# Layer 1's rotary attention rearranged: own queries, value bias by matmuls, value tiles between the scores, and four smaller edits

## The chip, the cores and the metric

The kernel is one program that runs on all 8 NeuronCores of a Trainium2 chip, with no exchange between them. The batch has 4 sequences of 512 tokens; two cores share a sequence. The metric is the device time in microseconds of the slowest core. Three runs of the kernel before gave 252.34, 251.43 and 252.51 us, a median of 252.34 us.

## The reference, cut to what matters

```python
# x: (4, 512, 256) float32
x = x + L0_attn(layernorm(x))      # gated linear attention
x = x + L0_ffn(layernorm(x))       # 8 experts of width 256, weights from a router
x = x + L1_attn(layernorm(x))      # rotary attention, 16 heads of 16
x = x + L1_ffn(layernorm(x))       # 16 experts of width 176, 2 shared ones, top 4

def L1_attn(x):                    # the stage that the change touches most
    xn = rms_norm(x, rms_w)
    q = apply_rope((xn @ wq + bq).reshape(B, S, 16, 16))
    k = apply_rope((xn @ wk + bk).reshape(B, S, 16, 16))
    v = (xn @ wv + bv).reshape(B, S, 16, 16)
    scores = where(causal, einsum('bshd,bthd->bhst', q, k) / 4, -inf)
    out = einsum('bhst,bthd->bshd', softmax(scores), v)
    return out.reshape(B, S, 256) @ wo + bo + x
```

## The kernel before, in words

Each core computes layer 0 for all 512 tokens of its sequence (4 tiles of 128, `NT`). In layer 1 it needs keys and values of all 4 tiles but only produces 2 of them (`NS` = 2, 256 tokens, `TQ`): one core of a pair owns tiles 0 and 3, the other 1 and 2 (`OWN`). The program is the same on all cores, so what differs comes in with the data.

A float32 product is made of three matmuls on pairs of rounded parts, high by high, high by low, low by high (`mm3`, L69 to L73). So each weight is converted once into a high and a low part: the experts' weights stream through a ring of 8 slots, where ScalarE rounds (`high`, L158) and GpSimd subtracts (`low`, L164); other weights are split by GpSimd alone (`Pair.split`, L114 to L117).

The engines run their own programs in the order written and meet by semaphores. Matmuls on data that nobody reads, `keep_clock` (L80, 512 columns of bf16 each), are put where TensorE would wait.

*Layer 0's experts* (`experts`, called for both layers). The norm goes by halves of the tokens. Then 16 chunks of 128 hidden units: in step c TensorE makes the gate and up products of chunk c+4 and the down product of chunk c-1. The down product of the last chunk is 4 tiles of 3 matmuls, and its end counts up `used`. `added` (L790) then adds the sums from PSUM to x on VectorE in two halves, both of which wait for `used`. GpSimd's order meanwhile is: low parts of chunks 6 and 7, then rotary's weights (w, the selection matrix `sel`, and wo), then the low parts of chunks 8 to 15.

*Rotary attention* (`rotary_attention`). VectorE takes the halves through `added`, statistics, roots (L1218 to L1220) and `xr` (L1222); TensorE transposes (L1371), with 12 dummy matmuls between the steps of each half; ScalarE and VectorE make xT's high and low parts (L1122, L1228). Then TensorE projects: keys in two groups of 128 rows (even and odd members of the rotated pairs), queries in two such groups, each for all 512 tokens, and the values of 4 tiles. It waits for `xT_lo` of the second half only after the first query group's first half. VectorE multiplies by the angles (`angled`, L1249) and adds: `krot` (L1255), and for queries L1261 and L1263. The angle tables hold zeros for the tokens of other cores, and L1263 adds two tiles together so that 256 own columns are left. ScalarE rounds, VectorE subtracts (L1258, L1265).

Four groups of 4 heads follow. For each, TensorE copies the rotated keys and queries into stacks by selection matmuls (L1409, L1410), ScalarE and VectorE move the stacks out of PSUM, the queries once per head with a mask (L1140, L1272), TensorE computes scores by query (L1433) and VectorE their maxima (L1282), which are transposed and placed in the query stack. Then scores by key (L1457), exponentials (L1152) and the weighted values (L1471). For the first group the order is: wait for both rotated low parts, keys stacked, queries stacked into bank 7, VectorE scales two heads, then ScalarE two. VectorE next adds the value bias (L1330, 4 instructions), then takes the maxima. Between the first scores TensorE runs dummy matmuls and stacks group 1.

*Layer 1's experts* use the same function with 2 tiles, so a half is one tile: norm of tile 0, then that of tile 1.

## Time and profile before

| What | us |
|---|---|
| Three runs: median (lowest to highest) | 252.34 (251.43 to 252.51) |
| The profiled execution's own time | 252.16 |
| Its span, slowest core | 250.0 |
| Its span, fastest core | 247.7 |
| TensorE, matmuls busy | 230.7 (92%) |
| VectorE busy | 160.8 (64%) |
| ScalarE busy | 126.5 (51%) |
| GpSimd busy | 117.6 (47%) |

The span runs from the first instruction to the last on one core; the execution's own time holds 2.16 us around it. Dummy matmuls count as busy, and the modelled ends of pipelined matmuls overlap, so that TensorE's 92% says little about what it waits for. The rows in the section below have the start in us from the span's beginning, the duration, the engine, the line, the operation, what it writes and reads, and in brackets the idle time before it with what ended that.

### The profile page before, as it was taken

What the parts mean: (1) busy time and instruction counts of PE and PEld (TensorE: products, weight loads), DVE (VectorE), ACT (ScalarE), POOL (GpSimd) and SP (SyncE); (2) the same over time, 40 slices, a digit from 0 to 9 for tenths busy, and PEclk for the clock granted to TensorE, in tenths of its full rate; (3) what the DMA queues carried; (4) which work ended last, traced back from release to release, by engine and by line L of the source; (5) the groups of instructions that cost most, each with busy time, mean ns of one, the idle gap of its engine ahead of it and who ended that gap; (6) DMA issues with size and microseconds to landing.
All of it is one profiled execution on the core that took longest, in us unless ns stands there. A gap on an engine that the chain in (4) does not pass through costs nothing.

```text
span 250.0 us, 4614 instructions; the slowest of 8 cores (247.7 to 250.0 us)
## 1 busy us (share of the span) xinstructions
PE 230.7 (92%) x1650; PEld 185.0 (74%) x1650; DVE 160.8 (64%) x439; ACT 126.5 (51%) x251; POOL 117.6 (47%) x137
## 2 busy tenths in 40 slices
PE   7798998699999999999899999998978989999994
PEld 2587865487788888898579445564746989999983
DVE  2779777749673635356778778883385976555572
ACT  2579863243444444425351347757624547666341
POOL 7319860200997353549400358405331259998200
PEclk9799999799999999999999999999999999999998
DMA  5889000880023242427600000000029704660001
GB/s 144 265 275 305 30 3 0 272 243 3 0 63 126 67 126 66 127 63 185 195 0 0 0 3 1 0 4 1 3 67 260 242 1 125 185 191 9 3 0 42
DMA packets 10166, 23.07 MB, mean 92 GB/s; under 512 B 2080, under 2 KB 3616, under 8 KB 10016
## 3 DMA queue, kind: packets, MB, share of 16 engines
q1 hardware_dynamic: 10144, 22.79, 30.6%
q8 instruction: 13, 0.21, 0.3%
q14 instruction: 9, 0.07, 0.1%
HBM read 22.52 MB, written 0.26 MB: 91 GB/s over the span
## 4 chain that ended last, share of the span: by engine, by line
PE 71%; DVE 16%; ACT 5%; issue 3%; DMA 2%; POOL 1%; SPq 1%; DVEq 0%; ACTq 0%
PE psum L71 17%; PE psum L73 16%; PE psum L72 16%; PE psum L80 4%; PE psum L1433 3%; DMA con<-in_con 2%; PE psum L1471 2%; PE psum L1457 2%; DVE psum L1282 2%; PE psum L527 2%; DVE x_h_lo L768 1%; PE psum L1460 1%; DVE psum L778 1%; ACT a_q_stack L1140 1%; DVE x_xhat L715 1%
## 5 line engine op out<-in xcount | busy, mean ns | idle before, releaser
L164 POOL TENSOR_TENSOR ring_lo<-ring_raw,ring_hi 128x128 fp32r<-128x128 f32 (+2 forms) x96 | 83.1, 899 | 61.5 <-ACT ring_hi L158 27.8
L71 PE MATMUL psum<-x_xT_hi,ring_hi 128*128 128x256 f32 (+1 forms) x166 | 54.6, 329 | 0.8 <-POOL ring_lo L164 0.7
L72 PE MATMUL psum<-x_xT_lo,ring_hi 128*128 128x256 f32 (+1 forms) x166 | 53.8, 324 | 0.0
L73 PE MATMUL psum<-x_xT_hi,ring_lo 128*128 128x256 f32 (+1 forms) x166 | 53.8, 324 | 0.0
L744 DVE TENSOR_TENSOR x_gat<-psum,x_sil 128x256 f32<-128x256 f32 (+1 forms) x41 | 21.6, 528 | 36.2 <-PE psum L73 35.2
L664 ACT ACTIVATE x_sil<-psum 128x256 f32<-128x256 f32 (+1 forms) x41 | 19.0, 469 | 37.7 <-PE psum L73 37.7
L158 ACT ACTIVATE ring_hi<-ring_raw 128x768 fp32r<-128x768 f32 x41 | 33.9, 846 | 6.4 <-DMA ring_raw<-in_f 6.4
L71 PEld LDWEIGHTS psum<-x_xT_hi,ring_hi 128*128 128x128 f32 x166 | 31.5, 190 | 3.6 <-POOL ring_lo L164 0.9
L73 PEld LDWEIGHTS psum<-x_xT_hi,ring_lo 128*128 128x128 f32 x166 | 31.5, 190 | 2.8
L71 PE MATMUL psum<-ring_hi,x_h_hi 128*128 128x256 f32 x114 | 32.5, 285 | 0.8 <-DVE x_h_lo L768 0.7
L72 PEld LDWEIGHTS psum<-x_xT_lo,ring_hi 128*128 128x128 f32 x166 | 31.5, 190 | 2.2
L72 PE MATMUL psum<-ring_lo,x_h_hi 128*128 128x256 f32 x114 | 31.9, 280 | 0.0
L73 PE MATMUL psum<-ring_hi,x_h_lo 128*128 128x256 f32 x114 | 31.8, 279 | 0.0
L778 DVE TENSOR_TENSOR psum<-psum,x_gat 128x256 f32<-128x256 f32 (+1 forms) x38 | 20.5, 540 | 4.8 <-PE psum L871 2.9
L685 ACT ACTIVATE x_h_hi<-psum 128x256 fp32r<-128x256 f32 (+1 forms) x38 | 18.0, 474 | 10.2 <-DVE psum L778 10.2
L71 PEld LDWEIGHTS psum<-ring_hi,x_h_hi 128*128 128x128 f32 x114 | 21.4, 188 | 2.2 <-DVE x_h_lo L768 1.4
L72 PEld LDWEIGHTS psum<-ring_lo,x_h_hi 128*128 128x128 f32 x114 | 21.4, 188 | 0.5
L768 DVE TENSOR_TENSOR x_h_lo<-psum,x_h_hi 128x256 fp32r<-128x256 f32 (+1 forms) x38 | 20.1, 529 | 2.4 <-ACT x_h_hi L685 2.0
L73 PEld LDWEIGHTS psum<-ring_hi,x_h_lo 128*128 128x128 f32 x114 | 21.4, 188 | 0.0
L80 PE MATMUL psum<-conb 128*128 128x512 bf16 x80 | 20.2, 379 | 0.8 <-DVE x L790 0.8
L1282 DVE CUSTOM_DVE_ANT_0 psum<-psum,conb 128x512 f32<-128x512 f32 (+1 forms) x32 | 17.3, 579 | 2.3 <-PE psum L1433 2.3
L1152 ACT ACTIVATE a_prob<-psum 128x512 f32<-128x512 f32 x24 | 14.3, 599 | 8.0 <-PE psum L1460 7.8
(308 smaller groups left out, 404.9 us busy)
## 6 DMA issues: line engine op xcount, KB each, us to landing
ring_raw<-in_f SPq DMA_DIRECT2D x41, 384.0 KB, 4.0
l_rope<-in_rope SPq DMA_DIRECT2D x1, 1092.5 KB, 9.8
l_w_raw<-in_w SPq DMA_DIRECT2D x1, 768.0 KB, 4.3
con<-in_con SPq DMA_DIRECT2D x1, 528.5 KB, 8.1
x<-in_x SPq DMA_DIRECT2D x2, 256.0 KB, 3.4
a_w_raw<-in_w SPq DMA_DIRECT2D x1, 512.0 KB, 7.7
l_sel_raw<-in_stack SPq DMA_DIRECT2D x1, 512.0 KB, 5.9
l_wo_raw<-in_wo SPq DMA_DIRECT2D x1, 512.0 KB, 7.4
```

The costliest lines, as they stand in the source:

```text
L71: pe.matmul(out, w_hi, x_hi, start=first, stop=False, skip_group_check=True)
L72: pe.matmul(out, w_hi, x_lo, start=False, stop=False, skip_group_check=True)
L73: return pe.matmul(out, w_lo, x_hi, start=False, stop=last, skip_group_check=True)
L80: pe.matmul(unread, left, right, start=True, stop=True, skip_group_check=True)
L158: act.activation(self.of(c).hi[:, :], self.of(c).raw[:, :], ACT.Copy).then_inc(self.s["high"], 1)
L164: last = pool.tensor_tensor(self.of(c).lo[:, part], self.of(c).raw[:, part], self.of(c).hi[:, part].bitcast(f32), ALU.subtract)
L664: act.activation(sil[c % DEEP][:, :], gate_at(c), ACT.Silu).then_inc(s["silu"], 1)
L685: act.activation(h_hi[c % HB][:, :], h_of(c), ACT.Copy).then_inc(s["h_hi"], 1)
L744: dve.tensor_tensor(gat[c % NG][:, :], up_at(c), sil[c % DEEP][:, :], ALU.mult).then_inc(s["gated"], 1)
L768: dve.tensor_tensor(h_lo[c % HB][:, :], h_of(c), h_hi[c % HB][:, :].bitcast(f32), ALU.subtract).then_inc(s["h_lo"], 1)
L778: dve.tensor_tensor(h_of(c), weights, gat[c % NG][:, :], ALU.mult).then_inc(s["scaled"], 1)
L1282: last = dve.tensor_tensor_reduce(score, score, later, 1.0, -BIG, ALU.add, ALU.max, mx[:, slot, h:h + 1])
```

## The change

1. **Own queries.** The weight holds the query columns twice (`W1N` 1024 instead of 768): once for each pair of tiles, with zeros in the copy that the core doesn't own. TensorE adds both products over the own tiles' columns in one 256-column group, so tables, `angled`, qa, qb and qrot are 256 wide and L1263 is gone. All key projections come ahead of the queries.
2. **Values.** Their bias comes from two matmuls of a row of ones with the bias's parts; ScalarE copies the values out, in two instructions. The four tiles are spread: tile 0 behind the first stacked keys, tile 1 behind the stacked queries, tiles 2 and 3 between the scores, in place of dummy matmuls.
3. **Stacked queries.** Group 0's are made in two banks, so that ScalarE no longer waits for VectorE; VectorE scales two heads in one instruction.
4. **Weight split.** Chunk 8's low part goes ahead of wo's conversion, and the bias's parts are made behind it.
5. **Norms.** Fewer dummy matmuls in rotary's norm; layer 1's experts make the roots of both tiles at once, ahead of either normalised tile; in both expert stages the dummies stand after five steps and ahead of the first transpose.
6. **Half.** The last chunk's down product also signals once the first half's tiles are done, and the first half of `added` waits for that.

```diff
-W1QA, W1KA, W1V, W1N = 0, 256, 512, 768
+W1Q, W1KA, W1V, W1N = (0, 256), 512, 768, 1024
...
 # experts, vector
         moments(0)
         if by_half:
-            roots(0)
+            roots(0, tiles_of(0))
             add_second(dve, 1)
             moments(1)
+            normalised(0)
+            roots(1, tiles_of(1))
         else:
             add_second(dve, 1)
-            roots(0)
-        normalised(0)
-        if not by_half:
             moments(1)
-        roots(1)
+            roots(1, slice(0, tiles))
+            normalised(0)
         normalised(1)
...
 # experts, added
-        dve.wait_ge(stream.s["used"], first_chunk + chunks)
+        if part < parts - 1:
+            dve.wait_ge(s["half"], 1)
+        else:
+            dve.wait_ge(stream.s["used"], first_chunk + chunks)
...
 # experts, tensor
+                if c == chunks - 1 and t == HT - 1:
+                    last.then_inc(s["half"], 1)
...
-        for f in range(2):
-            for step in ("stats", "var_eps", "rstd0"):
-                pe.wait_ge(s[step], f + 1)
-                if f == 0 or not by_half:
-                    keep_clock(pe, bank(5), *spare)
-            if f == 1 and by_half:
-                keep_clock(pe, bank(5), *spare, 1)
-            transposed(f)
+        steps = [(step, f, 2) for f in range(2) for step in ("stats", "var_eps", "rstd0")]
+        for step, f, times in steps[:5]:
+            pe.wait_ge(s[step], f + 1)
+            keep_clock(pe, bank(5), *spare, times)
+        transposed(0)
+        pe.wait_ge(s["rstd0"], 2)
+        keep_clock(pe, bank(5), *spare, 1)
+        transposed(1)
...
 # rotary, scalar
         def q_stacked(t):
             act.wait_ge(s["qs_psum"], t + 1)
-            if t == 0:
-                act.wait_ge(s["qs_dve"], 1)
             for hh in range(on_act(t)):
-                last = act.activation(q_stack[t % 3][:, hh, :], q_bank(t)[:, 0:TQ], ACT.Copy, scale=head(hh))
+                last = act.activation(q_stack[t % 3][:, hh, :], (bank(3) if t == 0 else q_bank(t))[:, 0:TQ], ACT.Copy, scale=head(hh))
...
+        def values(m):
+            act.wait_ge(s["v_psum"], m + 1)
+            act.activation(vs[:, 2 * m:2 * m + 2, :, 0:DH1], v_bank(m).rearrange("p (i h v) -> p i h v", i=2, h=H1), ACT.Copy).then_inc(s["v_sb"], 1)
+
+        act.wait_ge(ready["pad"], 1)
         k_stacked(0)
         q_stacked(0)
+        values(0)
         k_stacked(1)
         q_stacked(1)
+        values(1)
         maxima_turned(0)
...
 # rotary, vector
         dve.wait_ge(s["q_prod"], 2)
-        step(dve.tensor_tensor(qa[:, :], qa[:, :], qb[:, :], ALU.add))
-        by_slot = qa[:, :].rearrange("p (s j t) -> p s j t", s=NS, j=per_slot)
-        dve.tensor_tensor(qrot[:, :].rearrange("p (s t) -> p s t", s=NS), by_slot[:, :, 0, :], by_slot[:, :, 1, :], ALU.add).then_inc(s["q_rot"], 1)
+        dve.tensor_tensor(qrot[:, :], qa[:, :], qb[:, :], ALU.add).then_inc(s["q_rot"], 1)
...
         q_stacked(0)
-        dve.wait_ge(ready["pad"], 1)
-        for m in range(2):
-            dve.wait_ge(s["v_psum"], m + 1)
-            for i in range(2):
-                last = dve.tensor_tensor(vs[:, 2 * m + i, :, 0:DH1], v_bank(m)[:, i * D:(i + 1) * D].rearrange("p (h v) -> p h v", h=H1),
-                                         rows[:, 0:D].rearrange("p (h v) -> p h v", h=H1), ALU.add)
-        last.then_inc(s["v_sb"], 1)
         for m in range(NU):
             maxima(0, m)
...
 # rotary, tensor
-            for step, times in (("stats", 3), ("var_eps", 5), ("rstd0", 4)):
+            for step, times in (("stats", 3), ("var_eps", 4), ("rstd0", 3 - 2 * f)):
...
-        project(bank(4), W1QA, of(0))
         pe.wait_ge(s["xT_lo"], 2)
         for m in range(2):
             project(bank(2 + m), W1KA + m * P, of(1)).then_inc(s["k_psum"], 1)
-        project(bank(4), W1QA, of(1)).then_inc(s["q_psum"], 1)
-        project(bank(5), W1QA + P, slice(0, T)).then_inc(s["q_psum"], 1)
...
+        for m in range(2):
+            for o, tiles in enumerate(TILE_STEP):
+                for k in range(KC):
+                    col = W1Q[o] + m * P
+                    last = mm3(pe, bank(4 + m)[:, 0:TQ], w.hi[:, k, col:col + P], w.lo[:, k, col:col + P], own_hi[k][:, tiles, :], own_lo[k][:, tiles, :],
+                               (o, k) == (0, 0), (o, k) == (len(OWN) - 1, KC - 1))
+            last.then_inc(s["q_psum"], 1)
+
+        def values(i, ks=range(KC)):
+            out, tt = v_bank(i // 2)[:, (i % 2) * D:(i % 2 + 1) * D], slice(i * P, (i + 1) * P)
+            if 0 in ks:
+                pe.matmul(out, ones[:, :], bv_hi[:, :], start=True, stop=False, skip_group_check=True)
+                pe.matmul(out, ones[:, :], bv_lo[:, :], start=False, stop=False, skip_group_check=True)
+            for k in ks:
+                last = mm3(pe, out, xT_hi[:, k, tt], xT_lo[:, k, tt], w.hi[:, k, W1V:W1V + D], w.lo[:, k, W1V:W1V + D], False, k == KC - 1)
+            if i % 2 and KC - 1 in ks:
+                last.then_inc(s["v_psum"], 1)
...
         pe.wait_ge(s["rot_lo"], 1)
-        keep_clock(pe, bank(3), *spare, 4)
+        keys_stacked(0)
+        pe.wait_ge(ready["bv"], 1)
+        values(0)
         pe.wait_ge(s["rot_lo"], 2)
-        keys_stacked(0)
         queries_stacked(0)
-        keep_clock(pe, bank(3), *spare, 3)
-        pe.wait_ge(s["ks"], 1)
-        keep_clock(pe, bank(3), *spare, 3)
-        pe.wait_ge(s["qs_dve"], 1)
-        keep_clock(pe, bank(3), *spare, 2)
+        values(1)
         for m in range(NU):
             scores(0, m)
-            if m >= 1:
-                keep_clock(pe, bank(4), *spare, 2)
             if m == 1:
+                values(2, (0,))
+            elif m == 2:
                 keys_stacked(1)
-            if m == 3:
+            elif m == 3:
+                values(2, (1,))
                 queries_stacked(1)
+            elif m == 4:
+                keep_clock(pe, bank(4), *spare, 1)
+        values(3)
         scores(1, 0)
...
 # GpSimd, behind w and sel
+    def gpsimd_rest(pool):
         pool.wait_ge(s["wo_in"], 16)
         wo.split(pool, s["wo_hi"], 1, s["wo"])
+        pool.wait_ge(s["small"], 48)
+        pool.tensor_copy(ones[:, :], con[0:1, C_TRI:C_TRI + P])
+        pool.tensor_copy(bv_hi[:, :], rows[0:1, 0:D]).then_inc(s["bv_hi"], 1)
+        pool.wait_ge(s["bv_hi"], 1)
+        pool.tensor_tensor(bv_lo[:, :], rows[0:1, 0:D], bv_hi[:, :].bitcast(f32), ALU.subtract).then_inc(s["bv"], 1)
...
-                split_rotary_weights(pool)
-                for c in range(RING, CH0):
+                split_rotary_weights[0](pool)
+                stream.low(pool, RING)
+                split_rotary_weights[1](pool)
+                for c in range(RING + 1, CH0):
                     stream.low(pool, c)
```

## Rows read from the trace of the kernel before

**Rows 1.** Span and mean granted TensorE clock of two of the eight cores.

```profile
core 1: 250.0 us, clock 0.983
core 4: 248.6 us, clock 0.992
```

**Rows 2.** The chain that ended last, shares of the span by engine.

```profile
PE 71%; DVE 16%; ACT 5%; issue 3%; DMA 2%; POOL 1%; SPq 1%; DVEq 0%; ACTq 0%
```

**Rows 3.** Timeline of TensorE: start us, us, what; last expert chunk to first scores.

```profile
119.98 0.27 PE L73 MATMUL psum<-ring_hi,x_h_lo 128*128 128x256 f32 x1
...
127.96 0.60 PE L1371 MATMUL psum<-con,a_xr 128*128 128x128 f32 x4
...
128.94 0.28 PE L72 MATMUL psum<-a_xT_lo,l_w_hi 128*128 128x256 f32 x1
...
132.94 0.28 PE L73 MATMUL psum<-a_xT_hi,l_w_lo 128*128 128x256 f32 x1
...
141.11 0.73 PE L1433 MATMUL psum<-a_k_stack,a_q_stack 128*128 128x512 f32 x2
```

**Rows 4.** Timeline of VectorE (DVE), from layer 0's last sum to the stacked queries.

```profile
120.36 0.69 DVE L790 TENSOR_TENSOR x<-x,psum 128x512 f32<-128x512 f32 x1 [1.83 <-PE psum L73]
...
126.57 0.73 DVE L1222 TENSOR_SCALAR a_xr<-x,a_mv,a_roots 128x256 f32<-128x256 f32 x2
...
129.47 0.88 DVE L1228 SCALAR_TENSOR_TENSOR a_xT_lo<-psum,l_cols,a_xT_hi 128x256 fp32r<-128x256 f32 x2 [0.73 <-ACT a_xT_hi L1122]
...
131.85 0.75 DVE L1249 SCALAR_TENSOR_TENSOR a_ka<-psum,l_cols,l_rope 128x512 f32<-128x512 f32 x1 [0.86 <-PE psum L73]
...
136.12 0.69 DVE L1261 TENSOR_TENSOR a_qa<-a_qa,a_qb 128x512 f32<-128x512 f32 x1
136.85 0.43 DVE L1263 TENSOR_TENSOR a_qrot<-a_qa 128x256 f32<-128x256 f32 x1
137.76 0.43 DVE L1265 TENSOR_TENSOR a_qrot_lo<-a_qrot,a_qrot_hi 128x256 fp32r<-128x256 f32 x1 [0.48 <-ACT a_qrot_hi L1129]
139.25 0.88 DVE L1272 TENSOR_SCALAR a_q_stack<-psum,l_rope 128x256 fp32r<-128x256 f32 x2 [1.06 <-PE psum L1410]
```

**Rows 5.** Timeline of ScalarE (ACT) around the stacked queries.

```profile
137.31 0.42 ACT L1129 ACTIVATE a_qrot_hi<-a_qrot 128x256 fp32r<-128x256 f32 x1 [2.61 <-DVE a_qrot L1263]
...
140.22 0.84 ACT L1140 ACTIVATE a_q_stack<-psum,l_rope 128x256 fp32r<-128x256 f32 x2 [0.52 <-DVE a_q_stack L1272]
...
144.38 1.57 ACT L1140 ACTIVATE a_q_stack<-psum,l_rope 128x256 fp32r<-128x256 f32 x4 [0.90 <-PE psum L1410]
147.73 0.77 ACT L1146 ACTIVATE a_q_stack<-psum 2x256 fp32r<-2x256 f32 x2 [1.77 <-PE psum L1444]
```

**Rows 6.** Timeline of GpSimd (POOL): weight conversions, and a small one later.

```profile
65.68 1.47 POOL L115 CAST l_w_hi<-l_w_raw 128x1536 fp32r<-128x1536 f32 x1
67.23 3.52 POOL L117 TENSOR_TENSOR l_w_lo<-l_w_raw,l_w_hi 128x1536 fp32r<-128x1536 f32 x1
...
76.02 1.86 POOL L164 TENSOR_TENSOR ring_lo<-ring_raw,ring_hi 128x768 fp32r<-128x768 f32 x1
...
183.32 0.25 POOL L633 TENSOR_TENSOR e_router<-e_router_raw,e_router 128x32 fp32r<-128x32 f32 x1
```

**Rows 7.** Timeline of TensorE where layer 0's experts first read chunk 9.

```profile
82.56 0.39 PE L71 MATMUL psum<-x_xT_hi,ring_hi 128*128 128x512 f32 x1
```

**Rows 8.** Windows: length, busy PE, PEld, DVE, ACT, POOL; granted clock; DMA share, GB/s.

```profile
43.90:45.70 1.80, 0.00 (x0) 0.00 (x0) 1.73 (x8) 0.41 (x2) 0.00 (x0) 1.00 0.48 92
47.20:50.40 3.20, 3.20 (x16) 2.54 (x15) 1.66 (x4) 0.60 (x1) 1.64 (x1) 0.50 1.08 344
```

**Rows 9.** Timeline of VectorE in layer 1's second layer norm.

```profile
184.55 0.42 DVE L1364 TENSOR_TENSOR xo<-xo,psum 128x256 f32<-128x256 f32 x1
...
186.00 0.42 DVE L697 BATCH_NORM_STATS2 x_st<-xo 128x6 f32<-128x256 f32 x1
...
189.28 0.42 DVE L720 TENSOR_TENSOR x_xT_lo<-psum,x_xT_hi 128x256 fp32r<-128x256 f32 x1 [0.61 <-ACT x_xT_hi L656]
```

More of the change, by code:

```diff
@@ L1030, in sb @@
         return ctx.enter_context(nc.sbuf_tensor(f"a1_{name}", shape, dt))
-    w, wo, sel, rope, cols, rows, vs, mparts, ready = weights
+    w, wo, sel, rope, cols, rows, (ones, bv_hi, bv_lo), vs, mparts, ready = weights
     st, mv = sb("st", [P, NT, 6]), sb("mv", [P, NT, 2])
@@ L1270, in q_stacked @@
                 dve.wait_ge(s["qs_act"], t + 1)
-            for hh in range(on_act(t), HPT):
-                last = dve.tensor_scalar(q_stack[t % 3][:, hh, :], q_bank(t)[:, 0:TQ], head(hh), None, ALU.mult)
-            last.then_inc(s["qs_dve"], 1)
+            heads = HPT - on_act(t)
+            dve.tensor_tensor(q_stack[t % 3][:, on_act(t):, :], q_bank(t)[:, 0:TQ].unsqueeze(1).broadcast_to([P, heads, TQ]),
+                              rope[:, R_HEAD + on_act(t):R_HEAD + HPT].unsqueeze(2).broadcast_to([P, heads, TQ]), ALU.mult).then_inc(s["qs_dve"], 1)
         def maxima(t, m):
@@ L1394, in tensor, with stacked @@
             project(bank(2 + m), W1KA + m * P, of(1)).then_inc(s["k_psum"], 1)
[L1395 to L1402 removed]
+        own_hi, own_lo = ([xT[:, k, :].rearrange("p (i t) -> p i t", t=P) for k in range(KC)] for xT in (xT_hi, xT_lo))
+        for m in range(2):
[13 more added lines that the diff above has]
+            if i % 2 and KC - 1 in ks:
                 last.then_inc(s["v_psum"], 1)
[L1405 removed]
+        def stacked(t, which, hi, lo, n, out=None):
             at = (t * 2 + which) * 2 * P
[L1408 removed]
+            out = out if out is not None else stacks if which else q_bank(t)
             pe.matmul(out[:, 0:n], sel[:, at:at + P], hi[:, :], start=True, stop=False, skip_group_check=True)
@@ L1420, in queries_stacked @@
                 pe.wait_ge(s["ks"], t + 1)
+            if t == 0:
+                stacked(t, 0, qrot_hi, qrot_lo, TQ, bank(3))
             stacked(t, 0, qrot_hi, qrot_lo, TQ).then_inc(s["qs_psum"], 1)
@@ L1607, in pads @@
         pool.memset(vs[:, :, :, DH1:DH1 + 1], 1.0).then_inc(s["pad"], 1)
-    return (w, wo, sel, rope, cols, rows, vs, mparts, s), sync, gpsimd, pads
+    return (w, wo, sel, rope, cols, rows, (ones, bv_hi, bv_lo), vs, mparts, s), sync, (gpsimd, gpsimd_rest), pads
 def build(nc, dram, out):
@@ L1850 @@
     q, k = a["L1_attn_wq"], a["L1_attn_wk"]
-    host["w1"] = by_rows(np.concatenate([even(q), odd(q), even(k), odd(k), a["L1_attn_wv"]], 1))
+    queries = np.concatenate([even(q), odd(q)], 1)
+    w1 = [by_rows(np.concatenate([queries if own == tiles else np.zeros_like(queries) for own in OWN] + [even(k), odd(k), a["L1_attn_wv"]], 1))
+          for tiles in OWN]
     bq, bk, rw = a["L1_attn_bq"], a["L1_attn_bk"], a["L1_attn_rms_w"]
@@ L1860 @@
     for core in range(NCORES):
-        own = dict(host, **of_core[core % shares])
+        own = dict(host, **of_core[core % shares], w1=w1[core % shares])
         own["x"] = a["L0_attn_x"][core // shares]
```

41 lines of the change are left out of this document (17 added, 24 removed).

## The prediction

> **What bounds the kernel now.** I read the summary of the cores first. Core 1 is the slowest at 250.0 us with a mean granted clock of 0.983, core 4 took 248.6 us at 0.992 [rows 1]: part of what separates the cores is TensorE's clock. The chain of waits comes next: 71% of core 1's span is TensorE, 16% VectorE, 5% ScalarE [rows 2]. TensorE's share contains its dummy matmuls, which stand where it really waits for the others, so the stages have to be read by timeline. In layer 0's experts TensorE runs without a pause. The stretch that the change rearranges is another matter: from the last expert matmul at 119.98 us to the first scores at 141.11 us [rows 3], the end is set in turn by VectorE's norm, by the order of the projections and by a serial hand-over at the stacked queries. I call the start of the first scores S. Behind S the order by which maxima, exponentials and weighted values follow each other stays as it is, so what comes off ahead of S should come off the span, if the score stage itself gets no longer.
>
> **Ahead of S, step by step (core 1).**
>
> *Half signalled.* The last down product is 4 tiles of 3 matmuls, and `added` starts at 120.36 when all 12 are through [rows 4]. One 256-column matmul follows another every (132.94 - 128.94) / 34 = 0.118 us [rows 3]. Signalled 6 matmuls earlier, VectorE starts 0.7 us earlier; it was idle for 1.83 us there [rows 4]. Its chain up to `xr` moves with it: the end of the second half's `xr` goes from 126.57 + 0.73 = 127.30 to 126.6.
>
> *Fewer dummies.* `xr` ended at 127.30, but the transposes began at 127.96 [rows 3, 4]: TensorE was still working off dummies. The second half has 8 instead of 12 (4 x 512 columns, about 0.9 us), so the transposes should start when `xr` is there, at 126.65, that is 1.3 us earlier with the step above. The second half's xT_lo, at 129.47 to 130.35, becomes 128.2 to 129.05 [rows 4], the projections start at 127.5 instead of 128.8.
>
> *Own queries.* In matmul columns nothing changes: 24 products of 256 columns (2 groups, 2 copies, 2 row blocks, 3 parts) against 12 of 256 and 6 of 512. What changes is the order. 12 key matmuls take 1.4 us, TensorE then waits some 0.15 us for xT_lo at 129.05, and 12 + 24 matmuls of 0.118 us end at 133.3, visible to VectorE at 133.5 (the drain: 0.28 us of one matmul less 0.118 us). Before, VectorE was the late one here: its first key product began at 131.85, its last query sum ended at 137.28 [rows 4]. It now does 256-wide query products and no folding, at 0.43 us each like L1263 instead of 0.69 to 0.75 us. So it is through with the keys and waits for the second query group: product at 133.5, sum 133.95, rounding on ScalarE 134.4 (0.42 us, [rows 5]), subtraction 134.85 to 135.3. Before it ended at 138.19 [rows 4]: 2.9 us saved up to here. If the 256-wide forms cost no less than the 512-wide ones, 0.6 us of it is lost.
>
> *Stacked queries.* Keys stacked and the first value tile (8 matmuls, 0.94 us) fit between 133.6 and 135.1, in TensorE's wait. The query stacks are 4 matmuls of 256 columns, visible at 135.95. Before, VectorE scaled two heads (139.25, 0.88 us) and only then ScalarE two (140.22, 0.84 us) [rows 4, 5]; now they go side by side in different banks. ScalarE's 0.84 us decides: S at 136.9. If VectorE's one instruction for two heads costs more than its two did (0.88 us), the excess is added; 0.69 us, the row of a 512-wide instruction, is the lower bound. The step from the end of qrot_lo to S is then 1.6 us instead of 2.9. In all S moves by 141.11 - 136.9 = 4.2 us.
>
> The bias matmuls have a contraction over one row, of which the trace has none: between nothing and 0.118 us each, I take 0.118, and 2 x 2 of them stand ahead of S with room for 0.2 us. The Trainium skill ("TensorE: Matmul & The Clock Gate", Part 2, step 1) says that the time to load weights depends on the columns and not on the row count; by that the upper value holds.
>
> **Behind S.** TensorE loses its dummies and gets 16 value matmuls (1.9 us) within the 4.9 us from S to the first scores of group 1, which wait for ScalarE's four heads (144.38 + 1.57 us [rows 5]). VectorE loses the four bias additions, which lay in its wait. ScalarE gets two copies of 512 columns, which I price at the 0.69 to 0.75 us of such widths. The first falls between the two stacks of queries, where ScalarE waited 0.90 us; keys of group 1 are stacked one score later, but the query stack of group 1 comes at the same time. The second falls behind 145.95, where ScalarE was idle for 1.77 us until the turned maxima [rows 5]. I take 0, with 0 to 1.2 us for a delay of the maxima that this order might cause, and nothing for the single instruction in groups 2 and 3 (it saves up to 0.2 us each, off the path).
>
> **Layer 1's norm.** The second residual sum ends at 184.97, but the statistics of its tile began at 186.00 [rows 9], behind roots and xhat of tile 0. Now they start at 184.97. Behind them stand aggregate, epsilon and ScalarE's two steps as before (to 186.3), one set of roots (0.55 us), and both xhat (0.75 us); the second is ready at 187.6 instead of 188.33, and the second xT_lo, 189.28 before [rows 9], starts at 188.65: 0.6 us saved. Bounds: 0.3 (the transposes queue behind a dummy) to 0.8.
>
> **Layer 0's norm: the clock.** TensorE is idle from 43.9 to 45.7, and from 47.2 to 50.4 it is granted half its clock, 1.2 instead of 2.4 GHz [rows 8]; its matmuls fill that time. Core 4 has no such fall in the same view and ends 1.4 us sooner [rows 1]. The change puts four dummies of 512 columns (some 0.9 us) into that wait, behind the statistics and the epsilon of the second half. I expect the fall to go away. Of 3.2 us at half clock 1.6 are the loss if all of it is on the path; part is covered by the wait for xT_lo. I take 1.1, between 0 (the clock falls anyway) and 1.4.
>
> **GpSimd's order.** w grows by a third: (1.47 + 3.52) / 3 = 1.66 us [rows 6]. Chunk 8's low part, which began at 76.02 behind wo, is now ahead of it and early. Chunk 9's is late instead: behind 76.02 + 1.86 it could have ended at 79.7; now add 1.66 and three small instructions. At the large ones' rates per column (0.96 and 2.3 ns) these are 0.12 + 0.25 + 0.59 = 0.96 us, and with some 0.2 us fixed each, as the 0.25 us of a 32-column one suggests, 1.55 us. So it ends at 82.3 to 82.9, and TensorE reads chunk 9 at 82.56 [rows 7]: 0 to 0.5 us of stall with the restart, I take 0.2. From chunk 10 on there is room again. The conversions still end long before rotary needs them.
>
> **The sum.** 250.0 - 4.2 - 0.6 - 1.1 + 0.2 = 244.3 us of span. The profiled execution took 252.16, 2.16 more than its span, and lay 0.18 below the median of 252.34. So 244.3 + 2.16 + 0.18 = 246.6 us.
>
> **Rivals.**
>
> *A. The clock falls elsewhere.* Layer 1's norm gets its dummies earlier, and between the epsilon of its second tile and the transposes TensorE waits about 0.95 us without one (its waits there were under half a microsecond). The value matmuls also replace dummies between the scores. For it: core 1 fell after 1.8 us of idleness. Against it: the new waits are shorter and core 4, nearly as idle, didn't fall. A fall like that of rows 8 costs 1 to 1.4 us, as does a fall in layer 0 that stays: 247.8 us. The Trainium skill ("TensorE: Matmul & The Clock Gate", Part 1) calls the slow clock the default that activity lifts, which speaks against every dummy taken away; by it alone this case would be the likelier one.
>
> *B. The score stage gets longer.* ScalarE's value copy and the later stack of keys delay group 1, or VectorE's wide instruction is slow. The maxima of group 0 run back to back on VectorE, so 1 to 1.5 us must first be lost ahead of them: 247.9 us. For it: ScalarE has four duties in a row there. Against it: its idle times above.
>
> *C. Slower.* GpSimd's queue becomes late for good: the one-row instructions cost far more than their columns, and chunk 9, then 10 and so on reach TensorE late, in a stage where it never waits. It decides from 1.2 us for the three; to eat all that is gained they must take over 7 us. Then 252.4 to 254 us, taken as 253. Against it: the small instruction of rows 6 took 0.25 us.
>
> *D. The gain isn't there:* S is set by something that I don't see, and only the norm and the clock help: 250.5 us.
>
> **Chances.** Forecast 0.56 (its own range 245.5 to 247.3), A 0.22, B 0.15, C 0.03, D 0.04. A and B together give 249.2. For 8 in 10 the range is 245.2 to 248.9. Half a percent, 1.3 us, is what a measurement of this kernel can tell from no change; only C and a bad D lie above 251.0: faster 0.94, same 0.03, slower 0.03.
>
> **What would show it.** The first scores at about 137 us on core 1 less the layer 0 gain, so near 136; first and second query scaling side by side on ScalarE and VectorE; `added` 0.7 us ahead of the last matmul's reading; no transposes waiting for dummies; clock 1.00 at 47 to 50 us on all cores; chunk 9's low part ending within 0.5 us of its first use; the second xT_lo 4.7 us behind the second residual sum in the table of layer 1, now about 4.1. The forecast is wrong if from S to the first scores of group 1 more than 5.2 us pass, if ScalarE's value copy stands ahead of a stack that TensorE waits for, or if the granted clock shows a new fall.

## The result, and the profile after

The changed kernel took 248.01 us (median of 4 executions, 247.8 to 248.6), the kernel before beside it 251.88 us; the ratio is 0.985, with a 95% interval of 0.982 to 0.988. The gain is 3.9 us; 5.7 were forecast. 248.01 lies inside the range of 245.2 to 248.9, but above 247.3, where the likeliest case ended. Some executions of this kernel, before and after, run at a lower clock on one die or both for part of their time; all times and stages below are from executions, or from cores and stretches, that this left alone.

The page of the changed kernel first: the chain of waits, shares of the span.

```profile
PE 62%; DVE 20%; ACT 5%; POOL 4%; issue 3%; DMA 3%; SPq 0%; DVEq 0%; ACTq 0%
```

Against [rows 2] TensorE's share fell from 71 to 62% and VectorE's rose from 16 to 20%; GpSimd is a part of the chain with 4%. The cores (the slowest and the fastest):

```profile
core 3: 245.9 us, clock 0.991
core 6: 244.8 us, clock 1.000
```

They lie 1.1 us apart; in the kernel before it was 2.3 (250.0 and 247.7). I compare the slowest core of each, core 1 before and core 3 after, by stages. "Fold" is the step (L839 before, L843 after) in which TensorE adds the two parts of the router's logits; the first of its small matmuls stands near the start of each layer's experts, behind their norm. Each boundary is the start (or end) of one instruction in the timelines, and the profiled executions took 252.16 and 247.96 us.

| Stage | before | after | change | forecast |
|---|---|---|---|---|
| start to the first fold of layer 0's experts | 51.57 | 50.81 | -0.76 | -1.1 |
| to the start of x plus experts | 68.79 | 68.45 | -0.34 | -0.49 |
| to the end of the second half's `xr` | 6.94 | 7.26 | +0.32 | 0 |
| to the first scores, S | 13.81 | 10.98 | -2.83 | -3.5 |
| to the first scores by key | 7.45 | 7.83 | +0.38 | 0 |
| to the first fold of layer 1's experts | 42.31 | 41.77 | -0.54 | -0.6 |
| to the end of the span | 59.13 | 58.80 | -0.33 | 0 |
| sum | 250.0 | 245.9 | -4.1 | -5.7 |

Nothing failed in kind: each stage that was to gain gained. 1.6 us are missing, in small pieces, and two stages grew. VectorE, core 3, from x plus experts to the stacked queries (start, duration, engine, line and operation, output and input with shapes, and in brackets the idle time ahead and what ended it):

```profile
119.26 0.69 DVE L792 TENSOR_TENSOR x<-x,psum 128x512 f32<-128x512 f32 x1 [1.14 <-PE psum L73]
121.05 0.50 DVE L1222 TENSOR_SCALAR a_ve<-a_mv 128x2 f32<-128x2 f32 x1
...
133.61 0.48 DVE L1259 SCALAR_TENSOR_TENSOR a_qb<-psum,l_cols,l_rope 128x256 f32<-128x256 f32 x1
...
136.35 0.69 DVE L1280 TENSOR_TENSOR a_q_stack<-psum,l_rope 128x512 fp32r<-128x512 f32 x1 [0.89 <-PE psum L1420]
...
141.35 0.43 DVE L1290 CUSTOM_DVE_ANT_0 psum<-psum,conb 128x256 f32<-128x256 f32 x1 [0.52 <-PE psum L1445]
```

The idle time ahead of `added` shrank from 1.83 [rows 4] to 1.14 us, the 0.69 of six matmuls. `a_ve` (two columns) takes 0.50 us. The last row is a wait of 0.52 us in the middle of the score stage. ScalarE, core 3:

```profile
136.35 0.84 ACT L1143 ACTIVATE a_q_stack<-psum,l_rope 128x256 fp32r<-128x256 f32 x2 [0.77 <-PE psum L1420]
137.70 0.60 ACT L1171 ACTIVATE l_vs<-psum 128x512 f32<-128x512 f32 x1 [0.50 <-PE psum L73]
139.84 0.69 ACT L1138 ACTIVATE a_k_stack<-psum,l_rope 128x512 fp32r<-128x512 f32 x1 [1.54 <-PE psum L1420]
```

Both engines scale their queries from 136.35 on, where [rows 4, 5] had them one behind the other. TensorE, core 3, value tile 1, the first scores and what came behind them:

```profile
136.25 0.38 PE L1408 MATMUL psum<-l_bv_hi,l_ones 1*128 1x256 f32 x1
136.47 0.28 PE L1409 MATMUL psum<-l_bv_lo,l_ones 1*128 1x256 f32 x1
136.68 0.39 PE L71 MATMUL psum<-l_w_hi,a_xT_hi 128*128 128x256 f32 x1
136.90 0.28 PE L72 MATMUL psum<-l_w_lo,a_xT_hi 128*128 128x256 f32 x1
137.02 0.28 PE L73 MATMUL psum<-l_w_hi,a_xT_lo 128*128 128x256 f32 x1
...
137.50 0.63 PE L1445 MATMUL psum<-a_k_stack,a_q_stack 128*128 128x512 f32 x2
...
139.18 0.39 PE L1419 MATMUL psum<-a_krot_hi,l_sel 128*128 128x512 f32 x1
...
140.58 0.38 PE L1419 MATMUL psum<-a_qrot_hi,l_sel 128*128 128x256 f32 x1 [0.19 <-ACT a_k_stack L1138]
```

The matmuls of 256 columns normally start 0.12 us apart (136.90 to 137.02). Behind each of the two with a one-row operand, and once more behind the first full one, it is 0.21 to 0.22 us. So a value tile takes 1.25 us (136.25 to 137.50) instead of 0.94. ScalarE's queries were through at 137.19: the tile, not they, holds the first scores, by some 0.3 us. Behind S the second pair's keys are stacked at S + 1.68 (before: S + 0.83), and its queries wait for ScalarE's copy of them. The loads of a one-row and of a full operand, and the first scores of group 1:

```profile
134.44 0.18 PEld L1408 LDWEIGHTS psum<-l_bv_hi,l_ones 1*128 1x128 f32 x1 [0.36 <-issue]
134.87 0.19 PEld L71 LDWEIGHTS psum<-l_w_hi,a_xT_hi 128*128 128x128 f32 x1
142.96 0.63 PE L1445 MATMUL psum<-a_k_stack,a_q_stack 128*128 128x512 f32 x2
```

Group 1's scores come 142.96 - 137.50 = 5.46 us behind S; before it was 4.9.

GpSimd, core 3, around chunk 9, and TensorE's first read of that chunk:

```profile
76.41 2.42 POOL L117 TENSOR_TENSOR l_wo_lo<-l_wo_raw,l_wo_hi 128x1024 fp32r<-128x1024 f32 x1
78.77 0.28 POOL L1620 CAST l_ones<-con 1x128 fp32r<-1x128 f32 x1
...
79.47 0.72 POOL L1623 TENSOR_TENSOR l_bv_lo<-l_rows,l_bv_hi 1x256 fp32r<-1x256 f32 x1
80.16 3.63 POOL L164 TENSOR_TENSOR ring_lo<-ring_raw,ring_hi 128x768 fp32r<-128x768 f32 x2
...
113.89 7.63 POOL L164 TENSOR_TENSOR ring_lo<-ring_raw,ring_hi 128x128 fp32r<-128x128 f32 x18 [0.48 <-ACT ring_hi L158]
```

```profile
81.70 0.27 PE L73 MATMUL psum<-ring_hi,x_h_lo 128*128 128x256 f32 x1
82.05 0.50 PE L71 MATMUL psum<-x_xT_hi,ring_hi 128*128 128x512 f32 x1
```

The three small ones take 78.77 to 80.16, 1.4 us, and TensorE reads chunk 9 at 82.05, 0.23 us later than the pitch of 0.12 allows, with another 0.11 lost at the restart: 0.34 us. On the eight cores this stall is 0.23 to 0.51 us; before, there was none. Layer 1's norm on VectorE, core 3, and the granted clock in layer 0's norm, core 1 (columns as in [rows 8]):

```profile
181.33 0.42 DVE L1365 TENSOR_TENSOR xo<-xo,psum 128x256 f32<-128x256 f32 x1
181.79 0.43 DVE L697 BATCH_NORM_STATS2 x_st<-xo 128x6 f32<-128x256 f32 x1
...
185.07 0.86 DVE L719 TENSOR_TENSOR x_xT_lo<-psum,x_xT_hi 128x256 fp32r<-128x256 f32 x2 [0.62 <-ACT x_xT_hi L656]
```

```profile
47.20:50.40 3.20, 2.93 (x24) 2.48 (x24) 1.74 (x4) 1.16 (x2) 1.74 (x1) 1.00 1.03 241
```

The statistics of the second tile stand right behind its residual sum [rows 9], and where [rows 8] had half the clock it is 1.00, on all eight cores.

### The profile page after: what moved, and what is told of

Same layout as the page of the kernel before. It is cut to its first block, busy times and chain, and to the rows that moved or that the text cites. A ratio compares the mean times of both kernels' runs of the same rounds, so it can differ in the third digit from the quotient of the medians.

```text
span 245.9 us, 4590 instructions; the slowest of 8 cores (244.8 to 245.9 us)
## 1 busy us (share of the span) xinstructions
PE 226.8 (92%) x1642; PEld 183.4 (75%) x1642; DVE 158.2 (64%) x428; ACT 127.2 (52%) x253; POOL 120.4 (49%) x140
## 4 chain that ended last, share of the span: by engine, by line
PE 62%; DVE 20%; ACT 5%; POOL 4%; issue 3%; DMA 3%; SPq 0%; DVEq 0%; ACTq 0%
PE psum L71 15%; PE psum L72 14%; PE psum L73 14%; PE psum L1445 2%; PE psum L1483 2%; POOL ring_lo L164 2%; PE psum L1469 2%; DMA x<-in_x 2%; DVE psum L1290 2%; PE psum L527 2%; PE psum L80 1%; DMA ring_raw<-in_f 1%; DVE x_h_lo L767 1%; PE psum L1472 1%; DVE psum L777 1%
## 5 line engine op out<-in xcount | busy, mean ns | idle before, releaser
L80 PE MATMUL psum<-conb 128*128 128x512 bf16 (+1 forms) x56 | 14.3, 378 | 0.9 <-DVE x_st L697 0.7
```

The lines of the kernel that those rows point to most:

```text
L80: pe.matmul(unread, left, right, start=True, stop=True, skip_group_check=True)
```

## The experiments

My theory after this comparison: the shortfall has four causes that can be taken away one by one, namely the weight loads of the one-row matmuls (value tiles 0.3 us longer), the late stacked keys (score stage), chunk 9 on GpSimd, and GpSimd's work beside VectorE's `a_ve`. The rivals: ScalarE's value copies hold the score stage; bias matmuls cost that much at any number of rows; `a_ve` is slow for another reason. Where no core is named, a stage is the median over the cores. The single edits are read by their stages in one profile each and not by their total times, which don't resolve 0.3 us.

### The bias over 128 rows

```diff
-        pool.tensor_copy(ones[:, :], con[0:1, C_TRI:C_TRI + P])
+        pool.tensor_scalar(ones[:, :], con[:, C_TRI:C_TRI + P], 0.0, 1.0 / P, ALU.mult, ALU.add)
```

(and both bias tiles over all partitions)

> The two bias matmuls of each value tile contract over 128 rows (a ones tile of 1/128 everywhere, the bias on all partitions) instead of one row. My theory: in the changed kernel the one-row matmuls' weight loads are not pulled ahead, so that a value tile takes 1.24 us on TensorE where 0.94 was priced; with full rows value tile 0 takes 0.94 to 1.0, the stacked queries start 0.2 us earlier and the first scores come 0.4 us earlier after the end of the second half of x plus attention (10.98 us after it becomes 10.6), and the whole is 0.3 to 0.5 us shorter than the changed kernel. Rival 1: two added matmuls of 256 columns simply cost this much, however many rows: value tile 0 stays at 1.2 to 1.25 and nothing moves. Rival 2: ScalarE's q_stack copy (its end was 0.3 us ahead of the first scores) sets the first scores: value tile shorter, first scores only 0.25 us earlier.

TensorE, core 5, the value tile ahead of the first scores:

```profile
135.82 0.28 PE L1408 MATMUL psum<-l_bv_hi,l_ones 128*128 128x256 f32 x1
135.94 0.28 PE L1409 MATMUL psum<-l_bv_lo,l_ones 128*128 128x256 f32 x1
136.06 0.29 PE L71 MATMUL psum<-l_w_hi,a_xT_hi 128*128 128x256 f32 x1
...
136.91 0.73 PE L1445 MATMUL psum<-a_k_stack,a_q_stack 128*128 128x512 f32 x2
```

All start 0.12 us apart. From `xr` to S it is 10.70 us instead of 10.98, on all eight cores 10.65 to 10.71. So 0.3 us less, not the 0.4 expected: the tile is now through early and ScalarE's queries (end 136.86) set S, which was the second rival's mechanism, at about its size. The first rival is out. The score stage was 7.81, but it is measured from S, and S is not the same point in both: where a value tile sets S, the first maximum starts 0.44 us behind it, and where ScalarE's queries set S, as here and in the kernel before, 0.54. From the first maximum on, it took 7.27 us for 7.40.

### How many rows it takes

```diff
+                r = (64, 32, 96, 1)[i]
+                pe.matmul(out, ones[0:r, :], bv_hi[0:r, :], start=True, stop=False, skip_group_check=True)
```

> The bias matmuls contract over 64 rows in value tile 0, 32 in tile 1, 96 in tile 2 and one in tile 3 (row 0 of the ones tile is one, the others zero). Known: with one row, three matmuls in a row are 0.22 us apart instead of 0.118; with 128 rows all are 0.118 apart. My theory: a weight load is pulled ahead under the running matmul only if both use the full 128 rows, so 64, 32 and 96 rows cost the same 0.3 us per value tile as one row, tiles at 1.24 us. Rival: only very few rows (or one partition's feed) are slow: 64, 32 and 96 rows run at 0.118, tiles of 0.94 us, and only tile 3 is long.

TensorE, core 0: the two bias matmuls and the one behind them, in value tiles 0, 1, 2 and 3.

```profile
132.71 0.38 PE L1409 MATMUL psum<-l_bv_hi,l_ones 64*128 64x256 f32 x1
132.94 0.28 PE L1410 MATMUL psum<-l_bv_lo,l_ones 64*128 64x256 f32 x1
133.14 0.39 PE L71 MATMUL psum<-l_w_hi,a_xT_hi 128*128 128x256 f32 x1
...
134.52 0.38 PE L1409 MATMUL psum<-l_bv_hi,l_ones 32*128 32x256 f32 x1
134.74 0.28 PE L1410 MATMUL psum<-l_bv_lo,l_ones 32*128 32x256 f32 x1
...
136.23 0.28 PE L1409 MATMUL psum<-l_bv_hi,l_ones 96*128 96x256 f32 x1
136.35 0.28 PE L1410 MATMUL psum<-l_bv_lo,l_ones 96*128 96x256 f32 x1
136.47 0.28 PE L71 MATMUL psum<-l_w_hi,a_xT_hi 128*128 128x256 f32 x1
...
139.90 0.38 PE L1409 MATMUL psum<-l_bv_hi,l_ones 1*128 1x256 f32 x1
140.12 0.27 PE L1410 MATMUL psum<-l_bv_lo,l_ones 1*128 1x256 f32 x1
```

64, 32 and one row: 0.22 us apart. 96 rows: 0.12 us, as with 128. Both statements were wrong by half: it is not "anything short of 128 rows", and not "only very few". Of the row counts tried, 64 is slow and 96 is not.

### Keys early

```diff
             if m == 1:
-                values(2, (0,))
-            elif m == 2:
                 keys_stacked(1)
+            elif m == 2:
+                values(2, (0,))
```

> The second pair's stacked keys stand where they stood before the change, between the second and third score tiles, and the first half of value tile 2 a step later. My theory: the score stage (first scores to first scores by key) is 7.83 us in the changed kernel because the stacked keys of pair 1 come 0.85 us later, so ScalarE's k_stack copy ends at 3.03 us after the first scores and TensorE's stacked queries and VectorE's maxima wait for it; with the keys early it is 7.45 to 7.5, the maximum's idle 0.52 us ahead of the fifth maximum is gone, and the whole is 0.35 us shorter. Rival: the score stage is longer because ScalarE has the value copies (4 x 0.60 us) between its stacking copies; then moving the keys changes nothing or shifts the wait to the pair's q_stack, and the stage stays at 7.8. Second rival: the value halves go late and the value copies come late ahead of the products with the values: stage 7.45, but given back behind it.

The stage took 7.86 us: no gain, and my theory fails as stated. The maxima show why (VectorE, core 3):

```profile
137.39 0.70 DVE L1290 CUSTOM_DVE_ANT_0 psum<-psum,conb 128x512 f32<-128x512 f32 x1
...
138.60 0.70 DVE L1290 CUSTOM_DVE_ANT_0 psum<-psum,conb 128x512 f32<-128x512 f32 x1 [0.45 <-PE psum L1445]
```

The wait of 0.52 us ahead of the fifth maximum is gone, and one of 0.45 us stands ahead of the fourth: there TensorE now has half a value tile with the exposed loads, 0.9 us, between two score tiles.

### Chunk 9 first

```diff
                 stream.low(pool, RING)
+                stream.low(pool, RING + 1)
                 split_rotary_weights[1](pool)
-                for c in range(RING + 1, CH0):
+                for c in range(RING + 2, CH0):
```

> GpSimd makes the low part of chunk 9 ahead of the weights' conversion and of the bias's three operations. My theory: in the changed kernel TensorE waits about 0.35 us (core 3) to 0.5 us (core 1) for chunk 9's low part, which GpSimd begins at 80.2 us; with this order the wait at the first up projections of chunk 9 is gone and the stretch from layer 0's first fold to x plus experts is 0.35 to 0.5 us shorter. Rival: the wait is only moved, to the next chunk or to the conversion of wo, and the stretch stays within 0.1 us.

The stretch had a median of 68.22 us over the cores, 68.46 in the changed kernel. The stall at chunk 9 is gone everywhere. At chunk 10, two cores lose nothing, four 0.06 to 0.14 us, and cores 0 and 7 0.47 and 0.58 us (each with the restart). So the theory holds for six cores and the rival for two, where the stall moved one chunk on.

### GpSimd's low part out of the way

```diff
-                for c in range(CH0, CH0 + NEXT):
+                for c in range(CH0, CH0 + NEXT - 1):
...
+        stream.low(pool, CH0 + NEXT - 1, 6)
         pool.wait_ge(s["parts"], TOPS)
         residual()
```

> The low part of one chunk (7.63 us on GpSimd, 113.9 to 121.5) moves from ahead of the second half of x plus attention to behind GpSimd's last work in layer 1's attention, so that GpSimd is idle when VectorE forms a_ve. My theory: VectorE's a_ve (128x2) took 0.50 us in the changed kernel where it took 0.17 before because GpSimd's low part runs beside it and both share the port; with GpSimd idle it takes 0.17 and the stretch from x plus experts to the end of the second xr is 6.93 instead of 7.2 us. Rival: the 0.50 has another cause (ScalarE's or TensorE's reading of the same bank): it stays at 0.50. The late low part may cost up to 1 us somewhere in layer 1's experts, so the total says nothing by itself; the operation's duration decides.

VectorE, core 3:

```profile
119.95 0.17 DVE L1223 TENSOR_SCALAR a_ve<-a_mv 128x2 f32<-128x2 f32 x1
```

GpSimd, same core:

```profile
112.79 5.07 POOL L164 TENSOR_TENSOR ring_lo<-ring_raw,ring_hi 128x128 fp32r<-128x128 f32 x12 [0.48 <-ACT ring_hi L158]
```

The edit moves the last 6 of the 18 subtractions that took 7.63 us, one chunk of three, and not all of them as I had written. GpSimd is through at 117.86, `a_ve` takes 0.17 us and the stage 6.93 to 6.94 us on all eight cores: the theory holds. The late low part cost nothing that shows: layer 1's stages kept their lengths.

### The half not signalled

```diff
-        if part < parts - 1:
-            dve.wait_ge(s["half"], 1)
-        else:
-            dve.wait_ge(stream.s["used"], first_chunk + chunks)
+        dve.wait_ge(stream.s["used"], first_chunk + chunks)
```

> The first half of x plus experts waits for all of the last chunk, as before the change. My theory: half signalled brings 0.69 us at this point and gives 0.25 of it back, because a_ve then falls beside GpSimd's low part: here x plus experts starts 0.7 us later after the first fold of layer 0 (69.1 us after it), a_ve takes 0.17 us again, the end of the second xr is 6.93 us behind instead of 7.18, and the net is 0.4 us on every core. Rival: a_ve stays at 0.50 us and the net is 0.7 us; that would be at odds with the earlier run that moved the low part.

x plus experts came 69.1 us behind the first fold (+0.67), the next stage took 6.93 us (-0.25), S followed in 10.98 as before. The net worth of the edit is 0.42 us, as the theory had it.

### All four

The four edits above in one kernel.

> The four edits together: bias over 128 rows, stacked keys of pair 1 early, chunk 9's low part first, one low part moved out of the way of a_ve. What is known so far on single edits: full rows gave 0.30 us ahead of the first scores and left the score stage at 7.81; chunk 9 about 0.3; a_ve 0.25; the keys alone gave nothing (7.86), there because TensorE put 0.9 us of value tile 2 with its exposed bias weight loads between the third and fourth score tiles, so that the fourth maximum waited 0.45 us. My theory now: the score stage has two causes that stand in line, late keys and exposed weight loads, either of which alone holds it at 7.8; with both gone it is 7.45 to 7.5. Then the whole is 1.1 to 1.3 us below the changed kernel: 246.8, ratio to before about 0.980. Rival: ScalarE's value copies (0.60 us each) hold the stage at 7.8 whatever TensorE does: then 247.2 and a stage of 7.8.

It took 247.40 us (median of 4 executions), ratio to before 0.980, interval 0.978 to 0.982. From `xr` to S 10.67, the score stage 7.48 us (7.47 to 7.50 on all cores), `a_ve` 0.17. The stage confirms two causes in line: with full rows alone it was 7.81, with early keys alone 7.86, with both 7.48. Counted from the end of the second `xr` to the first scores by key, which doesn't depend on what sets S, the changed kernel takes 18.82 us, full rows alone 18.51, early keys alone 18.84, both 18.16: 0.31 us, nothing, and 0.66 together. ScalarE's value copies were in all of them, so they don't hold the stage. Only chunk 9 didn't pay: all eight cores stall at chunk 10, for 0.15 to 0.73 us with the restart, about as long as they did at chunk 9. GpSimd and TensorE on the worst, core 5:

```profile
77.74 1.84 POOL L164 TENSOR_TENSOR ring_lo<-ring_raw,ring_hi 128x768 fp32r<-128x768 f32 x1 [2.30 <-ACT ring_hi L158]
...
84.45 3.65 POOL L164 TENSOR_TENSOR ring_lo<-ring_raw,ring_hi 128x768 fp32r<-128x768 f32 x2
```

```profile
86.35 0.50 PE L71 MATMUL psum<-x_xT_hi,ring_hi 128*128 128x512 f32 x1 [0.47 <-POOL ring_lo L164]
```

GpSimd stood idle for 2.30 us, waiting for chunk 9, which it has ahead of `wo` in this order, and only then came to `wo` and the bias; that time it lacked at chunk 10. The stages add up to 0.9 to 1.0 us less than the changed kernel; the ratios to the kernel before are 1.3 us apart, with intervals that meet at 0.982. So this version is the faster one, by about 1 us.

### The dummies of layer 0's norm

```diff
-        steps = [(step, f, 2) for f in range(2) for step in ("stats", "var_eps", "rstd0")]
+        steps = [(step, f, 0 if by_half and f else 2) for f in range(2) for step in ("stats", "var_eps", "rstd0")]
```

> Only the dummies of layer 0's norm are put back as they were before the change (none in its second half). My theory: those dummies are what keeps TensorE's granted clock at 1.0 over 46 to 52 us, and are worth about 0.8 us on the slowest core: cores with a clock of 0.5 to 0.8 in that stretch come back (three or so of eight), the first fold of layer 0 comes 1.5 to 2 us later on them, and the whole is 0.5 to 1.1 us slower than the changed kernel. Rival: the fall did not depend on them (it is missing in this kernel too) and the whole stays at 248.0. Second rival: the added dummies cost something of their own, and the undisturbed cores get shorter by 0.2 or more.

It took 249.39 us, ratio 0.988 (0.986 to 0.990). By the ratios that is about 0.7 us slower than the changed kernel, but the two intervals overlap; what the edit does is read from the clock. Core 1 (columns as above):

```profile
44.00:46.00 2.00, 0.57 (x3) 0.08 (x1) 1.90 (x8) 0.20 (x1) 0.00 (x0) 1.00 0.00 0
46.00:48.00 2.00, 1.48 (x7) 0.90 (x8) 1.52 (x8) 0.81 (x2) 0.32 (x1) 0.71 0.48 160
48.00:50.00 2.00, 1.95 (x10) 1.38 (x9) 1.23 (x2) 0.60 (x1) 1.50 (x1) 0.50 1.10 307
```

TensorE was nearly idle to 46, then fell to 1.2 GHz. Cores 0, 1, 3 and 7 did so, and their first folds came at 51.03 to 51.98 us; on the other four, 49.94 to 50.48, some 1.4 us sooner in the mean. In the kernel before three of eight fell. In the changed kernel and in the eleven others here that keep the dummies, no core fell to half the clock at this point. Why four cores fell and the other four, nearly as idle (TensorE busy 0.12 to 0.68 us from 44 to 46, the fallen ones 0.33 to 0.59), did not, stays open.

### All value tiles at once

```diff
+        pe.wait_ge(ready["bv"], 1)
+        for i in range(NT):
+            values(i)
```

(behind the query projections; dummies of two stand between the scores)

> All four value tiles stand right behind the query projections, ahead of the stacked queries; dummies stand between the scores in their place. My theory: value tiles ahead of the stacked queries push them by 3 x 1.24 us less what TensorE waited for VectorE's rotation; the first scores come 2.6 to 2.9 us later (13.7 us after the second xr where the changed kernel has 10.98), the score stage shrinks from 7.83 to 7.45, and the whole is 2.2 to 2.5 us slower than the changed kernel, so about 250.3: nearly the kernel before. Rival: the spread is worth nothing because the value tiles' time comes back in the score stage in full: 248.0 to 248.5.

It took 251.9 us, ratio 0.997 (0.996 to 0.999). To S 14.45 us, 3.5 more; the score stage 7.80. Both numbers missed. S: four tiles at 1.34 us each (the first bias matmul, too, starts 0.20 us behind the one ahead of it) fill 132.5 to 137.8 on core 5, and then ScalarE has the stacked keys and the queries to scale one after the other, which in the changed kernel are apart. The stage: this kernel stacks the keys late too, and the 0.52 us ahead of the fifth maximum is there with no value matmul between the scores: late keys alone suffice for most of it. Beside the other edits, spreading the tiles is worth 3.5 us by this stage and 3.2 by the ratios, most of the change's gain.

### One scaling behind the other

```diff
+            if t == 0:
+                act.wait_ge(s["qs_dve"], 1)
```

> ScalarE's part of the first pair's stacked queries waits for VectorE's part (0.69 us), so that the two don't run side by side. My theory: the two ran side by side at no cost to each other, and ScalarE's end (0.31 us ahead of the first scores, which value tile 1 sets) has 0.31 us of slack: first scores 0.4 us later (10.98 becomes 11.35 to 11.45), the stage behind as it was. Rival: side by side they share a port and gain nothing: no change, or ScalarE's part gets shorter than 0.84 us.

To S 11.52 us, 0.53 more (0.4 to 0.45 expected), and the stage behind it 7.95. ScalarE's part took 0.84 us in both. Side by side costs neither anything. The slack of 0.31 us was used up; the signal from VectorE adds 0.09, and S then follows ScalarE directly, which is also why the stage behind S reads 0.1 us longer: from the first maximum on it took 7.41 us, 7.40 in the changed kernel.

### More dummies in the rotary norm

```diff
-            for step, times in (("stats", 3), ("var_eps", 4), ("rstd0", 3 - 2 * f)):
+            for step, times in (("stats", 3), ("var_eps", 5), ("rstd0", 4)):
```

> The rotary norm's second half has 5 and 4 dummies of 512 columns again instead of 4 and 1 (those of the half before grow alike). My theory: the transposes stand behind four more dummies of 0.22 us; the second xT_lo and all up to the first scores comes 0.5 to 0.7 us later, so the stretch from the end of the second xr to the first scores goes from 10.98 to 11.5 to 11.7. Rival: VectorE, not the transposes, sets the first scores, and the stretch stays at 11.0. No new fall of the clock in either.

TensorE, core 2:

```profile
126.80 0.60 PE L1372 MATMUL psum<-con,a_xr 128*128 128x128 f32 x4
```

`xr` was through at 126.23, the transposes began at 126.80. To S 11.43 us: 0.45 more, a little under the 0.5 to 0.7 expected. The clock stayed at 1.00.

### Layer 1's norm in the old order

```diff
-            moments(1)
-            roots(1, slice(0, tiles))
+            roots(0, tiles_of(0))
...
+            moments(1)
+            roots(1, tiles_of(1))
```

> Layer 1's norm in its old order (roots of tile 0 ahead of the statistics of tile 1). My theory: from the first scores by key to layer 1's first fold it takes 0.54 us longer (41.76 becomes 42.30, what the kernel before has), with the granted clock at 1.0 in both. Rival: the single value copies and the missing bias additions in the attention, not the norm, gave part of the 0.54 us: then 41.9 to 42.1.

42.28 to 42.31 us on cores 0 to 5, against 41.76 in the changed kernel and 42.30 before: all of the 0.54 us is the norm's order.

## Why the prediction was right or wrong

**Right in kind.** Half signalled: `added` 0.69 us earlier. Fewer dummies: the transposes wait for nothing else (127.96 behind an `xr` at 127.30 became 126.58 behind 126.52). Side by side scaling: 0.84 us and nothing on top, VectorE's wide form 0.69, its lower bound. Layer 1's norm: 0.54 for 0.6, shown by its undoing. The clock of layer 0: no fall on any core, and four falls with the dummies taken away.

**The bias matmuls, mis-sized.** I took 0.118 us each with an upper bound of the same. They take 0.22, and so does the matmul behind them: 0.30 us a tile more than a tile without the effect. Ahead of S that cost 0.3 us: the first tile pushed the stacked queries' matmuls and the second tile by 0.16 to 0.18 us, the second tile took 0.30 more, and only 0.3 of the two together shows in S, since without them ScalarE's queries set it. The rule that I quoted is about the duration of the load, and there the trace agrees: 0.18 us with one row, 0.19 with 128. What differs is when it can start. The Trainium skill ("TensorE: Matmul & The Clock Gate", Part 2, step 1) also says that a load is pulled ahead of running matmuls where row groups don't conflict or it goes to the background buffer; here, up to 64 rows, it was not; why is not shown. Had I priced an exposed load from a row where the trace of before shows one, the first matmul behind a stop (at 118.59 on core 1, with the next one 0.22 us behind it), the bound would have held it.

**The rest of the way to S.** 3.5 forecast, 2.83 measured, 0.30 of it the bias. The other 0.37 is spread: 0.06 on xT_lo, 0.13 up to the last query product, 0.06 on the rotation (products of 256 columns took 0.48 us, not 0.43), and about 0.1 on the drain of the stacked queries.

**The score stage, wrong.** I took 0, with 1.2 as the bound, because idle time on ScalarE covered the copies. It did: they took 0.60 us each and hold nothing. What I only noted, the keys stacked one score later, put their matmuls 0.85 us and ScalarE's k_stack 0.65 us later behind S (2.34 for 1.69), and TensorE's order made VectorE wait 0.52 us. The term is 0.38. The sign that I had named for this came up: more than 5.2 us from S to group 1's first scores, and it is 5.46. By it the forecast was wrong in this step, though its range held. Rival B's mechanism is there at a third of its price, through the keys and the exposed loads and not through the copy.

**VectorE beside GpSimd, a step that I did not have.** 0.32 us on core 3, 0.25 on most. The earlier `added` put `a_ve` beside a low part that had ended just ahead of it before. It takes back over a third of what the half brings.

**GpSimd's order, under-sized.** 0.34 us of stall on core 3 and 0.23 to 0.51 over the cores, for 0.2; the bound of 0 to 0.5 held but for a hundredth. The three small instructions took 1.4 us, in the upper half of the 0.96 to 1.55 that I had from the large ones' rates.

**The clock.** -0.76 for -1.1 between the slowest cores. The bound of 0 to 1.4 held, the value was high, because another core then is the slowest. This stage also differs by 1 us between cores without such a fall (49.78 to 50.81 in the changed kernel, where, as before, some cores have a clock of 0.72 from 8 to 14 us), and its median over the cores hardly moved (50.28 to 50.22), as three of eight had fallen: that the slowest core moved by 0.76 and not by less is in part luck, and the total of the undoing doesn't settle it. Rival A, a fall elsewhere, is in no trace: from the first fold to layer 1's first fold the granted clock is 1.00 on all cores, with the dummies taken from the rotary norm and between the scores. By the rule that I named beside it, from the Trainium skill ("TensorE: Matmul & The Clock Gate", Part 1), this was the likelier case; only its other half is seen here, that added activity in layer 0 kept the clock up.

**C and D** did not occur. The three small instructions did take more than the 1.2 us from which C was to decide, but GpSimd is in time again at chunk 10 on every core. The last 0.33 us of gain, behind layer 1's first fold, was not forecast. The stage differs by more than that between the cores, and its median moved by 0.05 us only, so it may be chance; it stays open. The time lies inside the range although 1.6 us of the gain are missing: the bias, the score stage and `a_ve` make 1.0 of them, the clock 0.34, and the 0.33 that nobody forecast took some of it back.

## What to carry to other kernels

A matmul with a short contraction is not free because it is small: look at the pitch of the next ones too, and fill up its rows if the data allow it. When a step is moved earlier, look up what the other engines do in the new place; here a two-column instruction lost 0.25 us to GpSimd, and a stack moved by one score, together with the exposed loads, cost 0.38. Where a stage has two causes in line, taking away one can show nothing: an experiment that finds no gain refutes only that this cause stands alone.

## What the runs showed of the hardware

- Weight loads of 1, 32 and 64 rows were exposed, at 0.20 to 0.23 us from matmul to matmul for 256 columns, the next full one included; with 96 and 128 rows it was 0.12.
- VectorE's TENSOR_SCALAR of 128x2 took 0.41 to 0.50 us on all cores while GpSimd subtracted 128x128 tiles, each 0.42 us (7.63 / 18), and 0.17 with GpSimd idle. It looks like a wait for the end of one GpSimd instruction. BATCH_NORM instructions beside it kept their durations. The Trainium skill ("SBUF — State Buffer", "Who interferes with whom") has VectorE's tensor_scalar in a two-port mode and GpSimd exclude each other for a whole instruction; the trace agrees in the size of the wait (0.24 to 0.33 us, less than one GpSimd instruction); which mode the instruction ran in is not shown. Of the kernel before, core 0 shows 0.33 us at the same instruction, where GpSimd's work ran on beside it. One core of the run with the keys early had 0.18 beside a busy GpSimd, so where the instructions meet decides.
